# Ten blocks of queries in the second attention, with its norm and projections in the same stage

## What was changed

`project` is gone; its work is at the head of `attend`. Own tokens aren't normed again: the query weights are multiplied by 1 or 0 for each half of the image (`wqh`) and two matmuls over both halves of the normed tokens are added in PSUM. The channels of Wq and Wk are laid out head by head in the innermost place, so that the six terms are stacked straight from the parts in SBUF; nothing goes through DRAM. Values are copied from PSUM to their place. The third part and the core's own residual are made on GpSimd. The banks of variances, products and values are single; the parts have three buffers. There are ten blocks, of 128, 384, 384, 384, 288 and 288, 384, 384, 384, 128 queries. Block 0 has 28 max steps, in the order in which keys arrive; the pace that ran ahead (`paced`) is gone.

```diff
-        widths = [[3 * C, 3 * C, 3 * C, 3 * C + LEFT], [3 * C + LEFT, 3 * C, 3 * C, 3 * C]]
+        widths = [[C, 3 * C, 3 * C, 3 * C, 2 * C + LEFT], [2 * C + LEFT, 3 * C, 3 * C, 3 * C, C]]
...
+        KEY_ORDER = (0, 3, 4, 1, 2, 5, 6)
+        products = [("k", n) for n in range(4)] + [("q", 0)] + [("k", n) for n in range(4, KEY_TILES)] + [("q", i) for i in range(1, QTILES)]
...
-                        soon = -(-(needed - ahead) // left) if left > 0 else needed - ahead
-                        some = min(max(soon, paced(g, kt) - paced(g, kt - 1)), len(every) - ahead)
...
+                some = min(-(-(needed - ahead) // left) if left > 0 else needed - ahead, len(every) - ahead)
...
+        steps = [("max", 0, half, i, kc) for kc in KEY_ORDER[:-1] for half in range(2) for i in range(len(tiles_of(0)[half]))]
...
+                for p, (what, n) in enumerate(products):
+                    sp.wait_ge(third_part, p + 1)
+                    for term, (qp, kp) in enumerate(TERMS):
+                        if what == "k":
+                            sp.dma_start(kept.ks[term:KD:len(TERMS), :, :, columns(n)].rearrange("c u h t -> c (u h) t"),
+                                         parts[:, p % PARTS, kp]).then_inc(stacked(what, n), DMA)
...
+                def third(p):
+                    what, _ = products[p]
+                    width = width_of(what)
+                    pool.wait_ge(second_part, p + 1)
+                    pool.tensor_tensor(parts[:, p % PARTS, 2, 0:width], remains[:, p % 2, 0:width], parts[:, p % PARTS, 1, 0:width],
+                                       ALU.subtract).then_inc(third_part, 1)
...
+                def multiply(p):
+                    what, n = products[p]
+                    if p:
+                        pe.wait_ge(rest_ok, p)
+                    if what == "k":
+                        pe.wait_ge(normed, n + 1)
+                        last = pe.matmul(qk_ps[:, 0:ROWT], wqk[:, 1], ln[:, columns(n)], start=True, stop=True)
+                    else:
+                        pe.wait_ge(wqh_ok, SHARES)
+                        for s in range(SHARES):
+                            last = pe.matmul(qk_ps[:, 0:QW], wqh[:, s], ln[:, OWN * s + QW * n:OWN * s + QW * n + QW],
+                                             start=(s == 0), stop=(s == SHARES - 1))
...
+                def first(p):
+                    width = width_of(products[p][0])
+                    act.wait_ge(qk_mm, p + 1)
+                    if p >= PARTS:
+                        act.wait_ge(stacked(*products[p - PARTS]), len(TERMS) * DMA)
+                    act.activation(parts[:, p % PARTS, 0, 0:width], qk_ps[:, 0:width], ACT.Copy).then_inc(first_part, 1)
...
-        for stage in (project, attend, experts):
+        for stage in (attend, experts):
```

More of the change, by code:

```diff
@@ L1425, in attend, with key_of, covered @@
         WIDE = max(width for _, _, width in blocks)
+        KEY_ORDER = (0, 3, 4, 1, 2, 5, 6)
+        products = [("k", n) for n in range(4)] + [("q", 0)] + [("k", n) for n in range(4, KEY_TILES)] + [("q", i) for i in range(1, QTILES)]
+        product = {what: p for p, what in enumerate(products)}
+        def key_of(kt):
+            return min(kt * C, PIX - C)
+        def covered(kt, n):
+            return all(x // ROWT in KEY_ORDER[:n + 1] for x in (kt * C, min(kt * C + C, PIX) - 1))
+        values_of = [[kt for kt in range(KT) if covered(kt, n) and not (n and covered(kt, n - 1))] for n in range(KEY_TILES)]
+        assert sum(values_of, [])and all(len(kts) <= 4 and kts == list(range(kts[0], kts[-1] + 1)) for kts in values_of)
         def whole_of(g):
@@ L1437, in tiles_of, with chunks @@
             return halves
-        steps = []
+        def chunks(g, half):
+            kcs = KEY_ORDER[-1:] if g == 0 else range(KEY_TILES)
+            return [("max", g, half, i, kc) for i in range(len(tiles_of(g)[half])) for kc in kcs]
+        steps = [("max", 0, half, i, kc) for kc in KEY_ORDER[:-1] for half in range(2) for i in range(len(tiles_of(0)[half]))]
         for g in range(NB):
             for half in range(2):
-                for n, (i, kc) in enumerate((i, kc) for i in range(len(tiles_of(g)[half])) for kc in range(KCHUNKS)):
-                    steps.append(("max", g, half, i, kc))
-                    if (g, half) > (0, 0) and n < SPLIT:
-                        before = (g, 0) if half else (g - 1, 1)
-                        if before != (0, 1):
-                            steps.append(("split", *before, n))
-                            if n == SPLIT - 1:
-                                steps.append(("turn", *before))
+                done = (g, 0) if half else (g - 1, 1)
+                ending = [] if done in ((-1, 1), (0, 1)) else [("split", *done, n) for n in range(SPLIT)]
+                for n, x in enumerate(chunks(g, half)):
+                    steps.append(x)
+                    if n < len(ending):
+                        steps.append(ending[n])
+                        if n == SPLIT - 1:
+                            steps.append(("turn", *done))
+                if ending and len(chunks(g, half)) < SPLIT:
+                    steps += ending[len(chunks(g, half)):] + [("turn", *done)]
                 if (g, half) in ((0, 1), (NB - 1, 1)):
@@ L1457, in attend, with last_of_half @@
         TILES = max(len(half) for g in range(NB) for half in tiles_of(g))
+        def last_of_half(g, half):
+            return max(k for x, k in place.items() if x[:3] == ("max", g, half))
         qs, ks = [kept.qs[:, u] for u in range(2)], [kept.ks[:, u] for u in range(2)]
+        weights = kept.weights
+        half_of, mean, quarter, wqk, wv, w_in = weights.half, weights.mean, weights.quarter, weights.wqk, weights.wv, weights.loaded
+        t, t_own = kept.t, kept.t_own
         vs = [m.sb(f"values{u}", [C, KT, HG, 2 * HC]) for u in range(2)]
@@ L1468, in attend @@
         prob = m.sb("weights", [C, RING, 2, WIDE])
-        most = m.sb("maxima_of_parts", [C, 2, TILES, KCHUNKS])
+        most = m.sb("maxima_of_parts", [C, 2, TILES, KEY_TILES])
         neg = m.sb("minus_maxima", [C, 2, TILES])
@@ L1472, in attend @@
         negp = m.sb("maxima_parts", [C, 2, TILES, 3], BF16)
+        eps = m.sb("eps_c", [C, 1])
+        before = prob[:].rearrange("p r h w -> p (r h w)")
+        ln = before[:, 0:PIX]
+        second_half = before[:, PIX:PIX + OWN]
+        xc = [before[:, PIX + ROWT * i:PIX + ROWT * (i + 1)] for i in range(2)]
+        sq = [before[:, PIX + ROWT * i:PIX + ROWT * (i + 1)] for i in range(2, 4)]
+        assert RING * 2 * WIDE >= PIX + max(OWN, 4 * ROWT)
+        w1, w2 = kept.w1[:].rearrange("p e f -> p (e f)"), kept.w2[:].rearrange("p e h c -> p (e h c)")
+        remains = w1[:, 0:2 * ROWT].rearrange("p (r t) -> p r t", r=2)
+        std = w1[:, 2 * ROWT:2 * ROWT + ROWT // 2].rearrange("p (r t) -> p r t", r=2)
+        wqh = w1[:, 3 * ROWT:3 * ROWT + SHARES * C].rearrange("p (s c) -> p s c", s=SHARES)
+        parts = w2.bitcast(BF16)[:, 0:PARTS * 3 * ROWT].rearrange("p (r k t) -> p r k t", r=PARTS, k=3)
         u_sb = kept.sums
@@ L1486, in attend, with columns, stacked, width_of @@
         assert last_of[1] < NB - 1 and blocks[-1][1] >= (gates.TILES - 1) * gates.EW
-        def paced(g, kt):
-            return int(kt * (blocks[g][2] + 50) * PACE)
-        def key_of(kt):
-            return min(kt * C, PIX - C)
+        def columns(n):
+            return slice(KEY_ORDER[n] * ROWT, KEY_ORDER[n] * ROWT + ROWT)
+        def stacked(what, n):
+            return k_in[KEY_ORDER[n]] if what == "k" else q_in[n]
+        def width_of(what):
+            return ROWT if what == "k" else QW
+        START = place["turn", 0, 1] + 1
+        plan = [("max", k) for k in range(START)] + [("logits", 0, s) for s in range(2)]
+        ahead = START
+        for g in range(NB):
+            follows = g + 1 < NB
+            needed = place["turn", g + 1, 1] + 1 if follows else len(every)
+            for kt in range(1, KT):
+                left = KT - SPARE - kt
+                some = min(-(-(needed - ahead) // left) if left > 0 else needed - ahead, len(every) - ahead)
+                for part, share in enumerate(((some + 2) // 3, (some + 1) // 3, some // 3)):
+                    if part < 2:
+                        plan.append(("logits", g, 2 * kt + part))
+                    else:
+                        plan.append(("sums", g, kt - 1))
+                    plan += [("max", k) for k in range(ahead, ahead + share)]
+                    ahead += share
+                if not follows and kt in GATE_STEPS:
+                    plan.append(("gate", kt))
+            if follows:
+                plan.append(("logits", g + 1, 0))
+            plan.append(("sums", g, KT - 1))
+            if follows:
+                plan.append(("logits", g + 1, 1))
+        assert ahead == len(every)
         with nc.Block() as block:
@@ new lines, in _ @@
+                pool.wait_ge(values_set, 2)
```

(195 more changed lines are left out.)

319 lines of the change are left out of this document (40 added, 279 removed).

## The program it belongs to

```python
x = x + _L0_conv_ref(_gn(x), ...)                    # windowed attention on sampled keys
t = _to_tokens(x)                                    # 4 images, 3136 tokens, 128 channels
t = t + _L1_attn_ref(_ln_t(t), Wq, Wk, Wv, Wo, bo)   # the stages changed here
t = t + _L1_ffn_ref(_ln_t(t), ...)                   # 8 experts, top 2
...
def _L1_attn_ref(x, Wq, Wk, Wv, Wo, bo):             # 8 heads of 16 channels
    q = x @ Wq; k = x @ Wk; v = x @ Wv
    q, k, v = (split(q), split(k), split(v))
    attn = jax.nn.softmax(jnp.einsum('bhid,bhjd->bhij', q, k) * SCALE, axis=-1)
    out = jnp.einsum('bhij,bhjd->bhid', attn, v)
    return out.transpose(0, 2, 1, 3).reshape(b, n, H * DH) @ Wo + bo
```

## Baseline

| what | value |
|---|---|
| time, median of 3 | 1440.77 us (1438.93 to 1443.6) |
| the profiled execution | 1440.84 us; span of its slowest core 1439.1 us |
| busy over the span | PE 90%, DVE 73%, ACT 61%, POOL 18% |
| `project`, first matmul to first max step | 730.9 to 802.9 us |
| max steps of block 0 | 802.9 to 853 us |
| the last block: maxima turned, sums copied out | 1262.6 to 1317.6 us |
| mean granted clock 797 to 845 us | 0.50; PE busy 40.34 of 48 us, DVE 42.28 |
| 900 to 960 us | clock 1.00; PE busy 58.84 of 60 us, DVE 52.85, ACT 39.81 |
| 1260 to 1290 us | clock 1.00; PE busy 26.35 of 30 us, DVE 7.58, ACT 24.17 |
| 1290 to 1310 us | clock 0.74 |

### Its profile

One profiled execution on the slowest core, in us unless ns is written; L12 is line 12 of the kernel. 1 busy time (PEld: TensorE's weight loads), 2 busy tenths in 40 slices (PEclk: granted clock), 3 DMA queues, 4 the chain that ended last, 5 costly groups with the idle time before them and its releaser, 6 DMA issues. The chain is left out here.

```text
span 1439.1 us, 26567 instructions; the slowest of 8 cores (1433.5 to 1439.1 us)
## 1 busy us (share of the span) xinstructions
PE 1301.1 (90%) x10152; PEld 703.4 (49%) x10152; DVE 1055.8 (73%) x1912; ACT 870.7 (61%) x1395; POOL 258.9 (18%) x243
## 2 busy tenths in 40 slices
PE   3599829999999999999968789999999999989999
PEld 2455316777777777777645123333333333323444
DVE  5599837777777777777646779888898888823763
ACT  2589816666666666666624016666666667676552
POOL 3834333232322222222060000000000000000000
PEclk9799969999999999999977559999999999999999
DMA  9666579777778687876129920000000000001000
GB/s 219 240 192 223 181 202 206 165 171 167 168 163 173 157 178 158 177 160 145 49 64 225 187 74 1 7 1 7 7 1 7 1 18 18 1 7 28 6 6 12
DMA packets 136134, 150.11 MB, mean 104 GB/s; under 512 B 61920, under 2 KB 131496, under 8 KB 134600
## 3 DMA queue, kind: packets, MB, share of 16 engines
q1 hardware_dynamic: 135144, 147.64, 42.5%
q10 hardware_dynamic: 864, 0.77, 0.2%
HBM read 58.06 MB, written 31.31 MB: 62 GB/s over the span
## 5 line engine op out<-in xcount | busy, mean ns | idle before, releaser
L1665 DVE TENSOR_REDUCE maxima_of_parts<-max_ps 128x1 f32<-128x448 f32 x686 | 385.1, 616 | 48.7 <-PE max_ps L1550 41.3
L1688 ACT ACTIVATE weights<-s_ps 128x768 f32<-128x768 f32 (+1 forms) x400 | 308.6, 823 | 146.8 <-PE s_ps L1565 146.6
L948 DVE CUSTOM_DVE_ANT_1 minus_logits<-logits_ps,bias_table 128x784 f32<-128x784 f32 x196 | 189.8, 969 | 79.1 <-PE logits_ps L826 79.1
L1550 PE MATMUL max_ps<-k_stack,q_stack 96*128 96x448 bf16 (+1 forms) x728 | 240.3, 380 | 6.2 <-PEq L1178 5.9
L1057 ACT ACTIVATE probs<-minus_logits,minus_max 128x784 f32<-128x784 f32 x196 | 185.6, 947 | 88.5 <-DVE minus_max L948 88.5
L1565 PE MATMUL s_ps<-q_stack,k_stack 99*128 99x384 bf16 (+1 forms) x800 | 198.8, 335 | 6.7 <-ACT weights L1688 6.1
L1577 PE MATMUL sums_ps<-weights,values 128*32 128x384 f32 (+1 forms) x1600 | 175.5, 511 | 0.3 <-ACT weights L1688 0.3
L707 DVE COPY probs_turned<-turned_ps 128x512 f32<-128x512 f32 x196 | 135.3, 690 | 49.1 <-PE turned_ps L850 49.1
L850 PE MATMUL turned_ps<-identity_w,probs 128*128 128x128 f32 x1176 | 163.6, 275 | 1.3 <-ACT probs L1057 0.9
L1550 PEld LDWEIGHTS max_ps<-k_stack,q_stack 96*128 96x128 bf16 (+1 forms) x728 | 66.8, 97 | 177.1 <-DVE maxima_of_parts L1665 133.4
L850 PEld LDWEIGHTS turned_ps<-identity_w,probs 128*128 128x128 f32 x1176 | 133.7, 141 | 32.3 <-issue 23.7
(11 more groups left out here) (219 smaller groups left out, 1528.8 us busy)
## 6 DMA issues: line engine op xcount, KB each, us to landing
k_window_stack<-k_window_parts SPq DMA_DIRECT2D x294, 196.0 KB, 5.0
scratch_samples<-samples_sb SPq DMA_DIRECT2D x8, 2401.0 KB, 9.9
samp<-scratch_samples SPq DMA_DIRECT2D x49, 392.0 KB, 4.4
off_w_taps<-in_off_w_taps SPq DMA_DIRECT2D x14, 504.0 KB, 4.9
bias_table<-in_bias_table SPq DMA_DIRECT2D x1, 5408.0 KB, 41.2
q_window_stack<-scratch_qw_parts SPq DMA_DIRECT2D x42, 112.0 KB, 5.0
k_stack<-scratch_k_parts SPq DMA_DIRECT2D x42, 112.0 KB, 4.6
patch<-in_patches SPq DMA_DIRECT2D x4, 882.0 KB
```

The costliest lines, as they stand in the source:

```text
L948: dve.tensor_tensor_reduce(out=logit[:, g].rearrange("p (h r c) -> p h r c", h=2, c=RS), in0=wide_bank("logits", n, g)[:, :, 0:HS].rearran ...
L1550: last = pe.matmul(bank[size * place_of:size * place_of + size, 0:ROWT], qs[u][0:KD, j, first:first + size], ks[u][0:KD, j, keys], start=T ...
L1665: dve.tensor_reduce(most[:, half, i, kc:kc + 1], bank[:, 0:ROWT], AX.X, ALU.max).then_inc(max_out, 1)
L1688: act.activation(prob[:, k % RING, :, 0:width], sps[s % 2][:, :, 0:width], ACT.Exp, scale=float(HC ** -0.5)).then_inc(weights_ok, 1)
```

## Measured

Run time went up by 0.59%.

The changed kernel takes 1449.35 us (median of four, 1448.1 to 1450.3) against 1440.24 us before (1438.93 to 1443.6): ratio 1.0059, 95% interval 1.0039 to 1.0079. It is slower by 0.6%. The profiled execution's slowest core, core 0, has a span of 1448.4 us; the other cores end between 1434.8 and 1447.2 us.

What follows compares the result with a forecast made beforehand. VectorE was to bound the second attention before the first logits, TensorE afterwards, ScalarE the last block. Gains of 19 and 31 us, mostly given back, end attention near 1303 instead of 1317.6 us; with 3 us for the clock, 1429 us, 1409 to 1445.

Steps and rivals of the forecast that it cites:

- The merge: Head of the second attention: without second norming, DRAM trip and stage's end, maxima begin near 784 us, 19 us gained.
- 28 max steps instead of 84 ahead of the first logits: Second attention, before block 0: at 0.53 us a reduction, logits begin after about 19 us instead of 50, 31 us more gained.
- The key tiles that don't shrink: Second attention's blocks: some 0.35 us of a key tile doesn't shrink with width; 50 key tiles more cost about 17 us.
- The eight blocks in the middle: Between first and last block: 288 wide 1.8 and 2.0 us a key tile, four of 384 2.27, others 2.1 and 1.8.
- Block 0: First block, 128 wide, carrying block 1's 84 max steps: VectorE sets it at 2.1 us a key tile, some 52 us.
- strongest way to the other side: TensorE keeps clock 0.5 through block 0 and again in the last block: 16 and 12 us, kernel 1454 us; slower: chance 0.16.
- The last block: Second attention's end, 128 wide: at most 1.2 us a key tile, stretched by the gates' chain, 30 us instead of 55.
- The sum: Second attention from first logits: 500 us against 465 before, so attention ends near 1303 instead of 1317.6 us.
- clock allowance: Narrow blocks of the second attention: 3 us added for a clock of 0.5 in part of them.

## Review

### Why the prediction was wrong

**The main cause.** The kernel is slower because the ten blocks of queries cost 28 us, more than the 20 us that the merged stage gains: with the merge and the eight blocks of before the kernel took 1421.04 us, with the ten blocks 1449.35 us, and the kernel before both 1440.96 us. The cause that the prediction counted with only 3 us is TensorE's clock in the first block, block 0: the granted clock stays at 0.50 there, so a key tile (one of 25 steps over the keys in each block) takes 2.62 us where one core that regained 1.00 took 2.13 us. The block takes 66.5 us instead of 25 x 2.13 = 53, and 3 us more are lost behind it before the clock is up. The other cause is the part of a key tile that doesn't shrink with its width, paid in 50 key tiles more.

What the narrow ends save doesn't make up for it, on the slowest cores of the two runs. The head, from the first reduction to the turned maxima of block 0, and the last block got 50.4 us shorter (48.8 to 18.1 and 52.6 to 32.9). Between them stand eight blocks of 426.3 us instead of six of 352.0, and block 0 takes 66.5 instead of 62.1 us: 78.7 us longer, which leaves the 28. Of the 74.3 us between, 53 are columns that moved there from the two narrow blocks and the head, (2 x 256 x 8 x 25 + 56 x 448) / 2400; the other 21 are 18 us of unshrinking parts and the 3 us behind block 0. With the clock up in block 0 the kernel would take some 1433 us: an estimate, 1449 less 13 and 3. It would beat the kernel before by half a per cent, and the eight blocks would still be better.

**The merge: right.** It was forecast that the first maxima would come 19 us earlier, near 784 us, without the second norming, the trip through DRAM and the stage's end. The first reduction came at 781.9 instead of 803.7 us, 21.8 us earlier, and the merge alone took the kernel to 1421.04 us, a ratio of 0.9856 (0.9835 to 0.9877).

**28 max steps instead of 84 ahead of the first logits: right.** (In a max step TensorE makes logits of 128 queries against 448 keys and VectorE reduces them.) The forecast was 19 us instead of 50; from the first reduction to the turned maxima it was 18.1 instead of 48.8 us.

**The key tiles that don't shrink: right in kind and nearly in size.** The forecast gave each key tile 0.35 us beside its columns. After, a block of 288 queries with 63 max steps beside it took 45.1 us: 1.80 us a key tile, of which (8 x 288 + 63 x 448 / 25) / 2400 = 1.43 us is the columns at 2.4 GHz, so 0.37 us are left. The block of 384 before the last leaves 1.78 - 1.49 = 0.29 us. For 50 key tiles that is 15 to 19 us against 17 forecast. The eight blocks in the middle came to 426.3 us, 7 us over their terms (419.5 us); 3 us of that are the block after block 0, which begins at the clock of 0.50 (59.6 us, where it was 57.0 on a core with the clock up).

**Block 0: the step that failed.** It was forecast that VectorE sets block 0 at 2.1 us a key tile, some 52 us, with 3 us in all for a low clock in narrow blocks. VectorE's pace was right: on core 4 of the trace, where TensorE was at 1.00, a key tile took 2.13 us. But TensorE was at 0.50 from the end of the projections to the end of block 0 on six of eight cores, and then VectorE waits 0.35 us for TensorE in each key tile: 66.5 us, 14.5 over the forecast. The prediction had named this as the strongest way to the other side, with 16 us for block 0 and 12 for the last block, and gave a slower kernel a chance of 0.16. Its reason, a TensorE idle between VectorE's reductions, fits the head; in block 0 itself TensorE's records are nearly without a gap. The trace of before should have raised the chance: the clock was 0.50 from 797 to 845 us, when TensorE worked only as VectorE let it, and it came back only within block 0, then 384 wide. The change keeps such a head and takes the wide block away. With 76 more matmuls in the head the clock stood at 1.00 on all cores from 780 us to the first exps, so the thin head is what keeps it low there. What in block 0 keeps it from coming back is not shown, only that more matmuls bring it back. With only the first block narrow the kernel took 1440.97 us, 19.9 us more than with eight blocks. That the clock is the cause, and not block 0's hand-overs, the runs show twice: with the max matmuls that run beside block 0 made twice the clock rose in it on all cores, and four cores did the heavier block in 59.6 to 64.3 us; with the 76 more matmuls ahead of block 0 alone, the cores that had 1.00 for a part of it took 59.3 and 60.8 us, six others 65.8 or 66.4.

The Trainium skill, "TensorE: Matmul & The Clock Gate", section "The HAM clock gate (the 'warmup' mystery)", has it that "activity releases the throttle", and its section "A second HAM failure mode: psum-queue depth-cycling" tells of short idle moments between groups of matmuls that make the clock go back and forth. By the first rule alone block 0 would have the clock back early, since its records on core 0 show TensorE busy 9.4 to 10.0 of every 10 us from 810 us on; the trace disagrees, at 0.50 without a break from 783 to 872 us on core 0. With the second it agrees on core 4: TensorE stood idle 1.26 us for the turning of the next block's maxima, the clock fell at 855 us and was back at 862. The six cores that stay at 0.50 through block 0 show no such going back and forth.

**The last block: right in kind, too small in size.** It was forecast at 30 instead of 55 us (52.1 by its sums) and took 32.9; the 12 us more that the other side had named did not come. The first tile of the router's gates, worked off between its key tiles, stops the exps and TensorE, and the clock falls there too; timeline of TensorE and windows of all engines after (in the windows busy us and instructions of PE, PEld, DVE, ACT and POOL, then granted clock):

```profile
1305.02 0.42 PE L1488 MATMUL sums_ps<-weights,values 128*32 128x128 f32 x8
1308.40 0.56 PE L1475 MATMUL s_ps<-q_stack,k_stack 99*128 99x128 bf16 x4 [2.95 <-ACT weights L1658]
```

```profile
1290.00:1310.00 20.00, 15.60 (x187) 6.91 (x185) 6.51 (x6) 14.57 (x35) 0.00 (x0) 0.98 0.05 11
1310.00:1330.00 20.00, 19.35 (x166) 10.18 (x167) 8.66 (x27) 8.39 (x25) 0.00 (x0) 0.51 0.02 4
```

On two cores the clock came back within the block, and it took 31.3 us. The narrow last block doesn't pay either: with only the last block narrow the kernel took 1434.33 us, 13.3 us more than with eight blocks. A wide last block is long because ScalarE sets most of it, with no max steps left for TensorE: before, four exps took 3.05 us and the next came 0.26 us later, and four exps are two key tiles. Cutting it moves its columns to blocks that TensorE fills and adds 25 key tiles.

**The sum.** From the turned maxima of block 0 to the last sums 503 us were forecast, clock allowance included; it was 525.7 us. Of the 23 us, 11.5 are block 0 beyond that allowance, 7 the eight blocks, 3 the last; 1.5 us lie in the adding, since the terms come to 501.5 and were put at 500. The first logits came 3 us earlier than forecast, at 800 us, and the experts took 122.7 us on the slowest core where they took 121.5.

### What to carry to other kernels

Cutting the first and last piece of a pipeline shortens its ends, but every piece pays its fixed part again; compare the two before the cut: here 0.3 to 0.4 us x 25 key tiles a block stood against 31 us of head, most of which only moved into a block that another engine paced. Where TensorE is paced by another engine, look in the profile for the stretch in which its clock comes back, and don't thin out that stretch. Time the parts of a joint change apart: here one part gained 20 us and the other lost 28.

### What the runs showed that was not expected

- Records that show TensorE busy throughout don't mean that its clock comes back. In block 0 it was at 0.50 for 60 us and more on six of eight cores, on core 0 with 9.4 to 10.0 of 10 us busy in every window from 810 us; in the same place with 384 wide blocks, merged, it came back between 834 and 839 us, 7 to 10 us after the maxima were turned.
- The same program on eight cores differs in it: block 0 took 58.5 to 66.5 us with the same work, 59.6 to 78.6 us in the run with doubled max matmuls. The kernel's time follows the unluckiest core.
- More matmuls made a stretch shorter on some cores: 59.6 to 64.3 us on four of eight with 84 x 448 columns more, against 66.5 us on most without. And 76 extra matmuls in the head, beside its 28 max steps, lengthened it by about 1 us (19.0 to 19.5 against 18.1 us), since VectorE's reductions pace it.
